# Routing, gathers and the down projection of a two-expert-layer kernel: normalising beside the out-projection, choices by quarter, later weight loads, a wide down matmul

## The edit

Five things. (1) In the second routing 28 of 32 tiles are normalised by VectorE between the additions of the last supertile's out-projection; only the last four follow it. (2) The second half of the choices is split in two quarters, so that after the last logits only eight tiles are left. (3) The load of the next expert's first-layer weights (2 MB) waits until the first group of the current expert has been turned. (4) The first group of a routing has a semaphore for each of its four row tiles, TensorE turns each as it lands, and ScalarE starts on the first channel half one transpose sooner. (5) High and low part of the down weights lie side by side, so that one 512-column matmul makes high x high in the left half of the bank and high x low in the right; a 256-column matmul adds low x high on the left. VectorE then takes two additions for a tile in place of one.

```diff
-BATCHES = [[(0, QT), (QT, QT), (2 * QT, 2 * QT)], [(0, TILES)]]
+CHUNKS = [(0, HT), (HT, QT), (HT + QT, QT)]
+BATCHES = [[(0, QT), (QT, QT), (2 * QT, 2 * QT)], [(0, TILES - SUPER), (TILES - SUPER, SUPER)]]
...
-        pr_hi, pr_lo = (part(halves, 2048 * i, HJ, C) for i in (4, 5))
+        pr = part(halves, 8192, HJ, 2 * C)
+        pr_hi, pr_lo = pr[:, :, 0:C], pr[:, :, C:2 * C]
...
             def stage_fc(r, e):

                 wait_past(sp, fc_split, (r * E + e) * 8)
+                if not (isinstance(e, int) and e == 0):
+                    sp.wait_ge(xg_turned, (r * E + e - 1) * NG + 1)
...
-                                                ).then_inc(xg_loaded[n % 2], 16)
+                                                ).then_inc(first_rows_loaded[i] if e == n == 0 else xg_loaded[n % 2], 16)
...
                     pe.wait_ge(xnt_copied, (r * NSUP + s + 1) * KC)
+                    if r == 1 and s == 0:
+                        pe.wait_ge(wo_added, TILES)
...
+            def turn_first(r):
+                wait_past(pe, xt_split, r * E * NG)
+                for i in range(SUPER):
+                    pe.wait_ge(first_rows_loaded[i], (r + 1) * 16)
+                    for kc in range(KC):
+                        t = pe.transpose(bank[6 + kc][:, i * P:(i + 1) * P], xg[0][:, i, kc * P:(kc + 1) * P], ident[:])
+                        if i == SUPER - 1 and kc == 0:
+                            t.then_inc(first_half_turned, 1)
+                t.then_inc(xg_turned, 1)
...
-                    ps = [(j, a, v) for j in range(HJ)
-                          for a, v in passes((s_hi[buf], s_lo[buf]), (pr_hi, pr_lo))]
-                    for k, (j, a, v) in enumerate(ps):
-                        mm = pe.matmul(bank[4 + t % 2][0:m, 0:C], a[:, j, o:o + m], v[:, j, :],
-                                       start=(k == 0), stop=(k == len(ps) - 1))
+                    for j in range(HJ):
+                        pe.matmul(bank[4 + t % 2][0:m, :], s_hi[buf][:, j, o:o + m], pr[:, j, :],
+                                  start=(j == 0), stop=False, skip_group_check=True)
+                        mm = pe.matmul(bank[4 + t % 2][0:m, 0:C], s_lo[buf][:, j, o:o + m], pr_hi[:, j, :],
+                                       start=False, stop=(j == HJ - 1), skip_group_check=True)
...
-                turn(r, 0, 0)
+                turn_first(r)
...
-                act.wait_ge(xg_turned, (r * E + e) * NG + n + 1)
                 for kc in range(KC):
+                    if isinstance(e, int) and e == n == kc == 0:
+                        act.wait_ge(first_half_turned, r + 1)
+                    else:
+                        act.wait_ge(xg_turned, (r * E + e) * NG + n + 1)
...
+            def choices(r, c):
+
+                first, n = CHUNKS[c]
+                tiles = slice(first, first + n)
+                of = logits[:, 0:n, :]
+                dve.wait_ge(logits_done, r * NSUP + (first + n) // SUPER)
...
+                if r == 1:
+                    set_constants()
+                for c in range(len(CHUNKS)):
+                    choices(r, c)
...
-                    v.tensor_tensor(y_sb[0:m, t % 2, :], bank[4 + t % 2][0:m, 0:C], y_bias[0:m, :],
+                    v.tensor_tensor(y_sb[0:m, t % 2, :], bank[4 + t % 2][0:m, C:2 * C], y_bias[0:m, :],
+                                    ALU.add).then_inc(y_half_added, 1)
+                    dve.wait_ge(y_half_added, u * Y_TILES + t + 1)
+                    v.tensor_tensor(y_sb[0:m, t % 2, :], bank[4 + t % 2][0:m, 0:C], y_sb[0:m, t % 2, :],
                                     ALU.add).then_inc(y_copied, 1)
...
+                    if last:
+                        deviations(1, 0)
+                        normalise_rows(0)
                     for b in range(SUPER):
+                        if last:
+                            for i in ((1,), (2, 3), (4, 5), (6,))[b]:
+                                normalise_rows(i)
                         add_output(s, b)
```

More of the change, by code:

```diff
@@ L255, in macaron @@
         xg_turned = sem("xg_turned")
+        first_rows_loaded = [sem(f"first_rows_loaded{i}") for i in range(4)]
+        first_half_turned = sem("first_half_turned")
         xt_hi_made, xt_split = sem("xt_hi_made"), sem("xt_split")
@@ L262, in macaron @@
         y_done = sem("y_done")
-        y_copied = sem("y_copied")
+        y_half_added, y_copied = sem("y_half_added"), sem("y_copied")
         y_stored = [sem("y_stored0"), sem("y_stored1")]
@@ L536, in count @@
                 def count():
-                    pe.wait_ge(hot_made, (r + 1) * TOPK * HALVES)
+                    pe.wait_ge(hot_made, (r + 1) * TOPK * len(CHUNKS))
                     pe.matmul(bank[3][:], before[:], hot, start=True, stop=True)
@@ L564, in turn_logits @@
                         i = s * SUPER + b
-                        m = pe.transpose(bank[(2, 5)[i // HT]][:, i * E:(i + 1) * E],
+                        m = pe.transpose(bank[(2, 2, 5, 0)[i // QT]][:, i * E:(i + 1) * E],
                                          logits_by_expert[0:E, s % 2, b * P:(b + 1) * P], ident[0:E, 0:E])
@@ L583, in turn @@
                 buf = n % 2
-                pe.wait_ge(xg_loaded[buf], [u * 96 + 64, u * 64 + 64, u * 96 + 96][n])
+                pe.wait_ge(xg_loaded[buf], [u * 96 - 64 * r, u * 64 + 64, u * 96 + 32 - 64 * r][n])
                 wait_past(pe, xt_split, u * NG + n)
@@ L834, in route @@
                     for n, (first, tiles) in enumerate(BATCHES[r]):
-                        if s == (0, 1, 3)[n]:
+                        if s == ((0, 1, 3), (0, 1))[r][n]:
                             deviation(r * len(BATCHES[0]) + n + 1, slice(first, first + tiles))
@@ L841, in route @@
                     copy(logits_by_expert[0:E, s % 2, :], bank[3 + s % 2][0:E, :]).then_inc(by_expert_copied, 1)
-                act.wait_ge(gap_made, (r + 1) * HALVES)
+                act.wait_ge(gap_made, (r + 1) * len(CHUNKS))
                 nc.scalar.activation(weight2[:], weight2[:], ACT.Exp).then_inc(exp_made, 1)
@@ L1066, in inverse_deviation, with choose @@
                 steps.after(v.reciprocal(rstd[:, tiles], rstd[:, tiles]))
-            def choose(of, k, h):
-                tiles = slice(h * HT, h * HT + HT)
-                wide_ = [P, HT, E]
+            def choose(of, k, first, tiles):
+                wide_ = [P, tiles, E]
                 ranks = rank[:].unsqueeze(1).to_broadcast(wide_)
-                picks = slice(k * TILES + h * HT, k * TILES + h * HT + HT)
-                t, found = top[k][:, tiles], best[:, picks]
+                picks = slice(k * TILES + first, k * TILES + first + tiles)
+                t, found, one = top[k][:, first:first + tiles], best[:, picks], chosen[:, 0:tiles, :]
@@ L1076, in choose @@
                 steps.after(v.tensor_reduce(t, of, AX_X, ALU.max))
[L1077 to L1093, removed]
+                steps.after(v.tensor_tensor(one, of, t.unsqueeze(2).to_broadcast(wide_), ALU.is_equal))
@@ new lines, in choose @@
+                steps.after(v.tensor_tensor(one, one, ranks, ALU.mult))
+                steps.after(v.tensor_reduce(found, one, AX_X, ALU.max))
+                steps.after(v.tensor_tensor(one, ranks, found.unsqueeze(2).to_broadcast(wide_), ALU.is_equal))
+                v.tensor_copy(hot.rearrange("p (e j) -> p j e", e=E)[:, picks, :], one).then_inc(hot_made, 1)
+            def choices(r, c):
[3 more added lines that the diff above has]
+                dve.wait_ge(logits_done, r * NSUP + (first + n) // SUPER)
+                steps.after(v.tensor_tensor(of, bank[(2, 5, 0)[c]][:, first * E:(first + n) * E].rearrange("p (i e) -> p i e", e=E),
+                                            router_bias[:].unsqueeze(1).to_broadcast([P, n, E]), ALU.add))
+                choose(of, 0, first, n)
+                dve.wait_ge(hot_made, (r * len(CHUNKS) + c) * TOPK + 1)
+                steps.after(v.scalar_tensor_tensor(of, chosen[:, 0:n, :], -BIG, of, ALU.mult, ALU.add))
+                choose(of, 1, first, n)
@@ L1094, in choices @@
                 v.tensor_tensor(weight2[:, tiles], top[1][:, tiles], top[0][:, tiles], ALU.subtract).then_inc(gap_made, 1)
-                dve.wait_ge(gap_made, r * HALVES + h + 1)
-                dve.wait_ge(hot_made, (r * HALVES + h) * TOPK + 2)
+                dve.wait_ge(gap_made, r * len(CHUNKS) + c + 1)
+                dve.wait_ge(hot_made, (r * len(CHUNKS) + c) * TOPK + 2)
             def set_constants():
@@ L1141, in make_lists, with normalise_rows, deviations @@
                                     ALU.mult).then_inc(tiles_marked, 1)
-            def route(r):
[L1144 to L1149, removed]
+            def normalise_rows(s):
+                for i in range(s * SUPER, (s + 1) * SUPER):
+                    v.tensor_scalar(xn[:, i, :], x[:, i, :], stats[:, i, 1:2], rstd[:, i:i + 1],
+                                    ALU.subtract, ALU.mult).then_inc(xn_made, 1)
+            def deviations(r, n):
```

(19 more changed lines are left out.)

## The computation

```python
def ffn(x):                                   # E = 8 experts, top K = 2, hidden 1024
    logits = x @ router_w + router_b
    probs, pos, idx, einp = expert_inputs(x, logits, cap)   # cap = 1228 slots of an expert, rows gathered
    h = einp @ w_c_fc + b_c_fc                # "up", 256 -> 1024
    g = einp @ w_gate + b_gate
    o = silu(h * g) @ w_c_proj + b_c_proj     # "down", 1024 -> 256
    return sum_k(probs[k] * o[idx[k], pos[k]])
x = x + 0.5 * ffn(layernorm(x))
x = x + attention(layernorm(x))               # ends in out @ W_o, the out-projection
x = x + 0.5 * ffn(layernorm(x))
```

## Where the time went without the edit

| | before |
|---|---|
| time, median of 3 (lowest to highest) | 2243.37 us (2241.15 to 2245.01) |
| the profiled execution: its own time, its span | 2247.8 us, 2246.1 us |
| TensorE matmul busy, VectorE busy, ScalarE busy | 91%, 57%, 54% |
| mean granted TensorE clock | 0.953 of full |
| L627, down: matmuls, mean | 3288, 283 ns |
| L1254, VectorE adds the bias: count, mean | 160, 422 ns |
| row gathers: count, median from issue to landing | 160, 2.8 us |

### Its profile

The page is one execution under the profiler, slowest core; times in us unless marked ns, Lnnn a source line. Parts: engine busy times, 40 slices in busy tenths (PEclk is TensorE's granted clock), DMA queues, the critical chain, the costliest instruction groups (busy, mean ns, idle before and its releaser), DMA issues.

```text
span 2246.1 us, 38505 instructions
## 1 busy us (share of the span) xinstructions
PE 2035.0 (91%) x14463; PEld 1753.1 (78%) x14464; DVE 1281.6 (57%) x2525; ACT 1210.6 (54%) x1957; POOL 360.8 (16%) x560
## 2 busy tenths in 40 slices
PE   5399999999996999999999999984899999999991
PEld 2289889898986788878888888862798899988891
DVE  5756555555555648576575755647545554555563
ACT  2266555655554747565565655623655665665540
POOL 0111011111102202112020200000201101110335
PEclk9599999999998999999999999986899999999995
DMA  6113221222122000000000000021221221232225
GB/s 207 63 48 96 87 82 55 85 89 96 41 96 65 20 1 21 8 13 18 4 20 6 15 1 1 1 84 58 90 68 62 86 77 43 88 96 83 74 66 156
DMA packets 84176, 133.15 MB, mean 59 GB/s; under 512 B 10200, under 2 KB 65824, under 8 KB 84064
## 3 DMA queue, kind: packets, MB, share of 16 engines
q1 hardware_dynamic: 69472, 94.67, 12.4%
q0 software_dynamic: 14592, 36.93, 6.0%
HBM read 98.84 MB, written 32.70 MB: 59 GB/s over the span
## 4 chain that ended last, share of the span: by engine, by line
PE 77%; PEld 8%; DVE 5%; ACT 3%; issue 3%; POOL 2%; DMA 1%; PEldq 1%; DVEq 0%; SPq 0%; POOLq 0%
PE bank L608 29%; PE bank L627 12%; PE bank L679 12%; PE bank L772 4%; PEld bank L627 4%; PEld bank L608 4%; PE bank L755 3%; PE bank L705 3%; PE bank L760 3%; PE bank L727 3%; PE bank L740 2%; POOL halves L454 1%; PE bank L557 1%; PE bank L714 1%; PE bank L589 1%
## 5 line engine op out<-in xcount | busy, mean ns | idle before, releaser
L608 PE MATMUL bank<-halves 128*128 128x512 f32 (+2 forms) x3744 | 774.0, 367 | 22.4 <-DVE halves L1213 22.4
L608 PEld LDWEIGHTS bank<-halves 128*128 128x128 f32 x3744 | 651.2, 191 | 129.5 <-issue 24.7
L627 PE MATMUL bank<-halves 128*128 128x256 f32 (+1 forms) x3288 | 403.1, 283 | 3.5 <-issue 2.9
L627 PEld LDWEIGHTS bank<-halves 128*128 128x128 f32 (+1 forms) x3288 | 397.3, 189 | 6.1 <-issue 4.5
L874 ACT ACTIVATE temp<-bank,bias_now 128x512 f32<-128x512 f32 (+1 forms) x312 | 200.3, 642 | 371.3 <-PE bank L608 371.0
L1232 DVE SCALAR_TENSOR_TENSOR temp<-bank,bias_fc,temp 128x512 f32<-128x512 f32 (+1 forms) x312 | 216.1, 692 | 229.9 <-ACT temp L874 226.3
L430 POOL DMA_INDIRECT wide<-normed,spare x160 | 164.5, 1028 | 1057.2 <-PE bank L589 859.7
L679 PE MATMUL bank<-halves 128*128 128x512 f32 x1152 | 285.7, 399 | 3.6 <-DVE halves L1366 2.3
L1239 DVE TENSOR_TENSOR halves<-temp,halves 128x512 fp32r<-128x512 f32 (+1 forms) x312 | 198.1, 635 | 126.7 <-ACT halves L826 123.6
L679 PEld LDWEIGHTS bank<-halves 128*128 128x128 f32 x1152 | 211.9, 189 | 51.6 <-issue 2.7
L826 ACT ACTIVATE halves<-bank 128x512 fp32r<-128x512 f32 (+1 forms) x176 | 90.2, 546 | 237.1 <-PE bank L589 123.6
(11 more groups left out here) (182 smaller groups left out, 2132.5 us busy)
## 6 DMA issues: line engine op xcount, KB each, us to landing
expert_out<-rows SPq DMA_DIRECT2D x144, 128.0 KB, 1.7
wide<-in_L_ffn_w_c_fc SPq DMA_DIRECT2D x16, 1024.0 KB, 5.5
wide<-in_L_ffn_w_gate SPq DMA_DIRECT2D x16, 1024.0 KB, 7.6
wide<-in_L_ffn_w_c_proj SPq DMA_DIRECT2D x16, 1024.0 KB, 5.3
normed<-wide SPq DMA_DIRECT2D x8, 1024.0 KB, 4.9
x<-in_L_attn_x SPq DMA_DIRECT2D x4, 1024.0 KB, 7.0
out_x<-x SPq DMA_DIRECT2D x32, 128.0 KB, 2.3
wide<-normed,spare POOLq DMA_INDIRECT x160, 2.8
```

The lines of the kernel that those rows point to most:

```text
L608: m = pe.matmul(bank[at + b][:, 0:w], a[:, kc, j * P:(j + 1) * P], v[:, kc, 0:w], start=(i == 0), stop=(i == len(ps) - 1))
L627: mm = pe.matmul(bank[4 + t % 2][0:m, 0:C], a[:, j, o:o + m], v[:, j, :], start=(k == 0), stop=(k == len(ps) - 1))
```

## A guess before measuring

TensorE was taken to set the pace in the experts, a serial chain in the routings. Gains of 9 + 5 + 7 + 1.6 = 22 us on different stretches add up to give 2221 us, between 2212 and 2232.

## On the chip

The changed kernel takes 2221.26 us (median of 5, 2220.15 to 2221.72), against 2243.37 us before: 22.1 us less, which would be a ratio of 0.9901.

What follows compares the result with a forecast made beforehand.

Steps and rivals of the forecast that it cites:

- the terms of the routings: In the routings: 5 us from normalising, 7 us from the first rows, 1.6 us from the choices.
- Normalising beside the out-projection: Between out-projection and first turn, second routing: the 6.5 us gap mostly closes, worth 5 us.
- normalisations hold back the out-projection's additions: At the out-projection's end: some additions come later, delaying TensorE's last two tiles by about 1 us.
- First rows: Both routings: last gather nears 2.8 us without the 2 MB load, two transposes remain; 3.5 us each, 7 us.
- the reserve for a VectorE that is still busy with weights: First rows of both routings: VectorE still settling weights lowers the gain from up to 4 us to 3.5 us each.
- Choices by quarter: End of each routing: choices of eight tiles left instead of sixteen, 0.8 us a routing, 1.6 us.
- Wide down: Experts' down projection: one wide and one narrow matmul replace three narrow ones, 9 us net.
- TensorE's saving: Down matmuls: about 0.011 to 0.013 us less a step over 1096 steps, 12 to 14 us.
- the second addition: At some nine experts' ends: TensorE waits about 0.45 us longer for VectorE, giving back 4 us.
- The way to the slower side: Down tiles, both layers: 137 wait 0.4 us for their bank, 55 us, giving 2276 us; chance of slower 0.04.

## Looking back

### Why the prediction was right in the sum, and where its terms were off

The forecast was 2221 us and the kernel takes 2221.26 us, 22.1 us less than before. The main cause lies in the routings: the normalising moved beside the out-projection is worth 8.1 us and the first rows 9.0 us, 17 of the 22 us. The wide down, forecast as the largest term, gives only about 4 us. That the sum came out within 1 us is luck: the terms of the routings were too small, that of the wide down too large, and the errors cancel.

- **Normalising beside the out-projection: forecast 5 us, worth 8.1 us.** The gap of 6.5 us was seen; what failed is the step that 1.5 us of it stay because normalisations hold back the out-projection's additions. They do not: eight normalisations take 2.67 us, less than a tile of the out-projection (3.3 us), and the out-projection took 13.35 us with them and 13.55 us without. And the forecast overlooked what the gap did to TensorE: after 6.5 us without work it turned its first 16 blocks in 3.6 us at a granted clock of 0.50 (1.2 GHz), and in 1.8 us at 1.00 (2.4 GHz) when it came straight from the out-projection. With the normalising put back behind the out-projection the kernel took 2229.74 us, 0.9929 of before in place of 0.9893, and the time from the out-projection to the first router matmul rose from 2.05 to 10.14 us. The timed runs are good to about 4 us here; the 8.1 us rest on the traces, where that time is 2.05 us in all four kernels with the normalising beside the out-projection and 10.14 to 10.15 us in all four without.
- **First rows: forecast 7 us, worth 9.0 us.** The mechanism was right: the 2 MB load collided with the last gather. The size was low: the forecast had 3.5 us for each routing, the way from the lists to the first up matmul got shorter by 4.96 and 4.35 us (16.13 to 11.17 and 15.12 to 10.78 us), and the reserve for a VectorE that is still busy with weights was not needed. With the holding of the load and the turning of rows as they land both put back the kernel took 2230.12 us and that way was 9.0 us longer in the two routings together than in the changed kernel. Taking away only the wait of the weight load cost 6.5 us of that: in the second routing the fourth row tile landed 6.14 us after its issue in place of 2.69 us, with the load issued 0.25 us after it, while the first three landed as in the changed kernel. The other 2.5 us are left for turning the rows as they land, which no run took alone. The Trainium skill, on the page DMA: Bandwidth & Descriptors, section "Queues, rings and completion order", says that each DMA engine goes round the queues for which it has work, packet by packet; by that a gather and a large load on two queues share the engines. The trace agrees in so far as the fourth tile is late; no run here shows the turns of the queues.
- **Choices by quarter: forecast 1.6 us, worth about 2.1 us.** VectorE's 14 operations after the last logits went from 4.82 us (1531.03 to 1535.85 in the trace before) to 3.75 us (1510.69 to 1514.44), 1.07 us in a routing. No run took this part alone, but from the last router matmul to the first list matmul the three kernels without it took 16.05 to 16.07 us in either routing, and the five with it 14.73 to 14.97 us.
- **Wide down: forecast 9 us net, worth 3.6 us (1.6 to 5.6) when it alone was put into the kernel before.** Two steps of the sum were off. TensorE's saving was put at 12 to 14 us, 0.011 to 0.013 us a step, from the pace of stretches divided by their counts; the two stretches it took give 0.0106 us a step, 11.7 us, and no run shows the upper end. A step went from 0.361 to 0.352 us, and the stretches lost 10.4 us; with only one addition on VectorE the wide down made the kernel 9.0 us faster (6.1 to 12.1). And the second addition was to give back 4 us, 0.45 us at nine experts' ends. It gives back 5.4 us by the timed runs with two additions and with one, about 5 us by their traces. The waits at the experts' ends are 2.6 us of that: they grew from 3.09 to 3.55 us, as forecast for one, but at five ends and not at nine. The rest was not in the forecast: 1.55 us at the start of the attention, of which 0.45 us are the later last store and the other 1.1 us a longer issue of the first gathers whose cause is open, and about 1 us in the tail. The forecast had no term for the granted clock either, which was 0.9529 in the mean with the wide down alone and 0.9545 before: by the spread of the executions of one kernel an estimated 1.5 to 3 us.
- **The way to the slower side,** every down tile waiting 0.4 us for its bank, did not come: a down tile takes 2.8 us of TensorE, two additions 0.9 us, and TensorE's waits after the change have none of a down matmul for an addition.

By these prices, 8.1 + 9.0 + 2.1 + 3.6 = 22.8 us, against 22.1 us measured. The first three are read from traces, and the wide down stays the least certain: 5.0 us by the traces and 3.6 us by the timed runs, a difference that the granted clock can account for by the estimate above. With prices this rough, the close sum is again in part luck.

### What to carry to other kernels

Price a gap in front of TensorE with what it does to the granted clock behind it: here 6.5 us of idle time cost 8.1 us. Where a matmul is made cheaper at the cost of another operation on a second engine, look for every place where that engine is the last to finish, at stage boundaries too, and not only for waits that the profile already shows. Compare the granted clock of the executions before a difference of a few us is put down to a stretch. A prefetch may be worth holding until a small transfer that the chain waits for has landed.

### What the runs showed of the hardware

- Two loads of 1 MB issued 0.25 and 0.73 us after a gather of 128 rows of 1 KB made it land after 6.14 us in place of 2.69 us.
- One fp32 normalisation of 128x256 shows as 0.40 us by itself, but eight in a row took 2.67 us, 0.33 us each; the second of two dependent additions of the same size began 0.46 us after the first, and the addition of the next tile, which does not depend on it, 0.34 us after that (234.88 and 235.22 in the trace after).
- After a wait of 3.1 us the next 48 up matmuls of 512 columns took 12.6 to 13.8 us in the trace before, against 11.2 us after a wait of 0.5 to 0.8 us. One trace had the clock in full where another had it halved, at the same place of the same work, which moves single stretches by 1 to 2 us.
